# One of eight depthwise convolutions moved from VectorE to TensorE, and TensorE's queue reordered

### What does this kernel compute?

```python
x = conv2d(x, w0, b0)
qkv = conv2d(conv2d(x, wqkv), wdw, groups=3 * DIM, pad='SAME')   # wdw: 3x3, one filter per channel
q, k, v = jnp.split(qkv, 3, axis=1)                              # then (b, 8 heads, 16, 256)
q = q / jnp.maximum(jnp.linalg.norm(q, axis=-1, keepdims=True), 1e-12)
k = k / jnp.maximum(jnp.linalg.norm(k, axis=-1, keepdims=True), 1e-12)
...
attn = jnp.einsum('bhcn,bhdn->bhcd', q, k) * temperature
...      # all but the dynamic_k largest of each row are masked
attn = jax.nn.softmax(attn, axis=-1)
out = jnp.einsum('bhcd,bhdn->bhcn', attn, v) * (a1 + a2 + a3 + a4)
```

### What does the change do?

The convolution of k of chunk 3 is taken from VectorE and given to TensorE as nine matmuls with nine further diagonals, ahead of all other convolutions there; ScalarE copies its result into the place where VectorE wrote it. TensorE's transposes and scores of chunks 0 and 1, and ScalarE's copies of the transposes, stand earlier in their queues. The first hunk and the semaphores' names are cut.

```diff
@@ -244,6 +244,7 @@
 
 
         PROJ, Z, GN = (0, 1, 3, 2), 4, 5
+        KCONV = 5
         VCONV, SCORES, SPREAD, ATTENDED = (6, 7), (4, 5), (6, 7), (0, 3, 6, 7)
 
         LN_BANKS = (((1, 2, 0, 2), (4, 5, 0, 5), (6, 7, 0, 7), (0, 7, 0, 7)),
@@ -345,9 +346,11 @@
 
             pool.wait_ge(s_consts_in, 16)
             pool.wait_ge(s_vecs_in, 16)
-            for j in range(9):
-                w = V_WDW + 2 * 9 + j
-                nc.gpsimd.tensor_scalar(diag[:, j, :], ident, vecs[:, w:w + 1], 1.0, ALU.mult, ALU.mult).then_inc(s_diag, 1)
+            for t in (1, 2):
+                for j in range(9):
+                    w = V_WDW + t * 9 + j
+                    nc.gpsimd.tensor_scalar(diag[:, t - 1, j, :], ident, vecs[:, w:w + 1], 1.0, ALU.mult, ALU.mult)\
+                        .then_inc(s_diag, 1)
 
             pool.wait_ge(s_order_in, 16)
             tri = order[:, 0:HD * HD].unsqueeze(1).to_broadcast([P, BC, HD * HD])
@@ -432,7 +435,11 @@
 
             def norms(c):
 
-                act.wait_ge(s_taps, 18 * (c + 1))
+                if c < NC - 1:
+                    act.wait_ge(s_taps, 18 * (c + 1))
+                else:
+                    act.wait_ge(s_taps, 18 * c + 9)
+                    act.wait_ge(s_k, 1)
                 for b in range(c * BC, (c + 1) * BC):
                     for t in range(2):
                         nc.scalar.activation(squares_out[:, t, b * N:(b + 1) * N], batch_rows(t, b), ACT.Square,
@@ -454,14 +461,21 @@
                     act.wait_ge(s_tps, BC * c + j + 1)
                     nc.scalar.activation(qkt[:, i].rearrange("p a n -> p (a n)"), ps[:, i, :], ACT.Copy).then_inc(s_t, 1)
 
+            def keys_out(c):
+                act.wait_ge(s_kps, 1)
+                nc.scalar.activation(acc[:, 1, c * CHUNK_ROWS:(c + 1) * CHUNK_ROWS].rearrange("p (b r) w -> p b r w", b=BC)
+                                     [:, :, 0:IMG, :], ps[:, KCONV, :].rearrange("p (b r w) -> p b r w", b=BC, r=IMG),
+                                     ACT.Copy).then_inc(s_k, 1)
+
             norms(0)
+            keys_out(NC - 1)
             v_out(0)
+            qkt_out(0)
             norms(1)
             v_out(1)
-            qkt_out(0)
+            qkt_out(1)
             norms(2)
             v_out(2)
-            qkt_out(1)
             norms(3)
             nc.scalar.activation(touch[:, 0:1], eps[:, :], ACT.Exp)
             qkt_out(2)
@@ -730,16 +744,27 @@
                 pe.wait_ge(s_proj, 4 * c + 4)
                 if c == 0:
 
-                    pe.wait_ge(s_diag, 9)
+                    pe.wait_ge(s_diag, 18)
                     pe.wait_ge(s_fb, 1)
                 if c >= 2:
                     pe.wait_ge(s_v, c - 1)
                 for j in range(9):
                     start = c * CHUNK_ROWS * ROW + (j // 3) * ROW + j % 3
                     a = img[:, 2, start:start + CHUNK_ROWS * ROW].rearrange("p (b r w) -> p b r w", b=BC, r=IROWS)
-                    ins = nc.tensor.matmul(ps[:, VCONV[c % 2], :], diag[:, j, :], a[:, :, 0:IMG, 0:IMG], start=(j == 0),
+                    ins = nc.tensor.matmul(ps[:, VCONV[c % 2], :], diag[:, 1, j, :], a[:, :, 0:IMG, 0:IMG], start=(j == 0),
                                            stop=(j == 8))
                 ins.then_inc(s_vps, 1)
+
+            def key_conv(c):
+
+                pe.wait_ge(s_proj, 4 * c + 2)
+                pe.wait_ge(s_diag, 9)
+                for j in range(9):
+                    start = c * CHUNK_ROWS * ROW + (j // 3) * ROW + j % 3
+                    a = img[:, 1, start:start + CHUNK_ROWS * ROW].rearrange("p (b r w) -> p b r w", b=BC, r=IROWS)
+                    ins = nc.tensor.matmul(ps[:, KCONV, :], diag[:, 0, j, :], a[:, :, 0:IMG, 0:IMG], start=(j == 0),
+                                           stop=(j == 8))
+                ins.then_inc(s_kps, 1)
 
             def transposes(c):
 
@@ -761,6 +786,8 @@
 
                 if c == 0:
                     pe.wait_ge(s_z, NC)
+                if c == 1:
+                    pe.wait_ge(s_k, 1)
                 if c >= 2:
                     pe.wait_ge(s_a, c - 1)
                 for j in range(BC):
@@ -771,12 +798,13 @@
                                                start=(m == 0), stop=(m == 1))
                 ins.then_inc(s_aps, 1)
 
+            key_conv(NC - 1)
             vconv(0)
+            transposes(0)
             vconv(1)
-            transposes(0)
-            vconv(2)
             scores(0)
             transposes(1)
+            vconv(2)
             scores(1)
             transposes(2)
             scores(2)
@@ -1037,7 +1065,7 @@
                 rows = CHUNK_ROWS - 1
                 dve.wait_ge(s_proj, 4 * c + 2)
                 for j in range(9):
-                    for t in range(2):
+                    for t in range(2 if c < NC - 1 else 1):
                         a = tap(t, j, c * CHUNK_ROWS, rows)
                         o = acc[:, t, c * CHUNK_ROWS:c * CHUNK_ROWS + rows, :]
                         w = vecs[:, V_WDW + 9 * t + j:V_WDW + 9 * t + j + 1]
@@ -1045,7 +1073,7 @@
                             ins = nc.vector.tensor_scalar(o, a, w, None, ALU.mult)
                         else:
 
-                            dve.wait_ge(s_taps, c * 18 + 2 * (j - 1) + t + 1)
+                            dve.wait_ge(s_taps, c * 18 + (2 * (j - 1) + t + 1 if c < NC - 1 else j))
                             ins = nc.vector.scalar_tensor_tensor(o, a, w, o, ALU.mult, ALU.add)
                         ins.then_inc(s_taps, 1)
```

More of the change, by code:

```diff
@@ L139, in build @@
         v = take(T)
-        diag = take(9, P)
+        diag = take(2, 9, P)
         qkt = take(2 * BC, 4, P)
@@ L199, in build @@
         s_foldps, s_fw, s_fb = map(sem, ("fold_ps", "folded_weights", "folded_biases"))
-        s_pps, s_proj, s_zps, s_z, s_vps, s_v = map(sem, ("proj_ps", "proj_ready", "z_ps", "gate_summed", "vconv_ps", "v_ready"))
+        s_pps, s_proj, s_zps, s_z, s_vps, s_v, s_kps, s_k = map(sem, ("proj_ps", "proj_ready", "z_ps", "gate_summed", "vconv_ps", "v_ready", "kconv_ps", "k_ready"))
         s_sq, s_nsd, s_scaled, s_tps, s_t, s_aps, s_a = map(
```

### What did one profiled run look like?

One profiled execution on the slowest core, in us unless ns is written; L12 is line 12 of the kernel. 1 busy time (PEld: TensorE's weight loads), 2 busy tenths in 40 slices (PEclk: granted clock), 3 DMA queues, 4 the chain that ended last, 5 costly groups with the idle time before them and its releaser, 6 DMA issues.

```text
span 497.3 us, 3980 instructions
## 1 busy us (share of the span) xinstructions
PE 403.2 (81%) x1018; PEld 188.1 (38%) x1018; DVE 440.6 (89%) x557; ACT 373.7 (75%) x534; POOL 33.0 (7%) x37
## 2 busy tenths in 40 slices
PE   3999929398997599799999999964899956656574
PEld 2334525264582344344444444421344412212121
DVE  4999999663436899999999999999999999999996
ACT  1574343526366989998999989988998899989980
POOL 7000012022311200000000000000000000000000
PEclk9999968699887599999999999999899998898979
DMA  8500000000000000000000000000000000000000
GB/s 314 225 0 2 0 0 0 2 0 0 1 0 1 0 1 1 0 0 0 1 1 0 0 0 1 0 0 22 0 0 0 0 0 21 1 0 21 0 1 22
DMA packets 3200, 7.93 MB, mean 16 GB/s; under 512 B 368, under 2 KB 2672, under 8 KB 2928
## 3 DMA queue, kind: packets, MB, share of 16 engines
q1 hardware_dynamic: 2608, 7.08, 3.6%
q10 hardware_dynamic: 576, 0.66, 0.5%
HBM read 6.69 MB, written 1.05 MB: 16 GB/s over the span
## 4 chain that ended last, share of the span: by engine, by line
DVE 48%; PE 35%; issue 6%; ACT 6%; DVEq 2%; DMA 1%; SPq 0%; ACTq 0%
PE ps L929 13%; PE ps L957 12%; DVE arena L1240 10%; DVE arena L1238 10%; DVE arena L1049 9%; DVE arena L1255 6%; DVE arena L1257 3%; PE ps L837 2%; PE ps L856 2%; ACT x L599 2%; DVE arena L1232 2%; ACT arena L573 1%; DMA x<-in_x 1%; PE ps L316 1%; PE ps L800 1%
## 5 line engine op out<-in xcount | busy, mean ns | idle before, releaser
L957 PE MATMUL ps<-arena,w 128*128 128x512 f32 (+1 forms) x288 | 138.8, 631 | 46.3 <-DVE arena L1255 32.4
L957 PEld LDWEIGHTS ps<-arena,w 128*128 128x128 f32 x288 | 54.7, 198 | 129.9 <-issue 91.3
L572 ACT ACTIVATE arena<-arena 128x1024 f32<-128x1024 f32 x80 | 83.9, 1049 | 25.6 <-DVE arena L1232 23.8
L1240 DVE SCALAR_TENSOR_TENSOR arena<-arena,kn 128x1024 f32<-128x1024 f32 x80 | 102.9, 1286 | 0.0
L929 PE MATMUL ps<-arena,w 128*128 (+1 forms) x216 | 96.8, 610 | 5.9 <-ACT arena L642 3.5
L1238 DVE TENSOR_TENSOR arena<-arena 128x1024 f32<-128x1024 f32 x80 | 97.3, 1216 | 0.0
L573 ACT ACTIVATE arena<-arena,kn 128x1024 f32<-128x1024 f32 x80 | 90.7, 1134 | 0.0
L599 ACT ACTIVATE x<-arena,neg_knots 128x512 f32 (+1 forms) x128 | 84.4, 707 | 0.0
L1255 DVE SCALAR_TENSOR_TENSOR arena<-arena 128x1024 f32 (+1 forms) x60 | 73.2, 1220 | 3.2 <-DVE arena L1240 2.6
L929 PEld LDWEIGHTS ps<-arena,w 128*128 128x128 f32 x216 | 42.1, 195 | 60.5 <-issue 56.2
L1232 DVE TENSOR_SCALAR arena<-x,kn 128x1024 f32<-128x1024 f32 x60 | 48.3, 805 | 2.2 <-ACT x L599 2.2
(11 more groups left out here) (166 smaller groups left out, 354.3 us busy)
## 6 DMA issues: line engine op xcount, KB each, us to landing
w<-in_w SPq DMA_DIRECT2D x2, 2304.0 KB, 13.5
x<-in_x SPq DMA_DIRECT2D x4, 256.0 KB, 5.6
out<-t SPq DMA_DIRECT2D x4, 256.0 KB, 2.2
arena<-in_wa ACTq DMA_DIRECT2D x1, 288.0 KB, 5.3
arena<-in_wb SPq DMA_DIRECT2D x1, 256.0 KB, 6.5
consts<-in_consts ACTq DMA_DIRECT2D x1, 192.0 KB, 4.2
arena<-in_consts ACTq DMA_DIRECT2D x1, 136.0 KB, 6.8
vecs<-in_vecs ACTq DMA_DIRECT2D x1, 28.0 KB, 5.9
```

Source lines behind the costliest of these rows:

```text
L572: nc.scalar.activation(outer[:, g], neg[:, g], ACT.Square).then_inc(s_uv, 1)
L957: ins = nc.tensor.matmul(out_bank(c), w2[:, m, k, :], operand(n0 + m, k), start=(m == 0 and k == 0), stop=(m == MT - 1 and k == SLOTS - 1))
L1240: nc.vector.scalar_tensor_tensor(inner[:, g], neg[:, g], kn[:, 0:1], inner[:, g], ALU.add if g < NG - 1 else ALU.subtract, ALU.mult)\
```

### How fast was the old version?

| | us |
|---|---|
| median of 3 runs | 499.45 (499.2 to 499.54) |
| the profiled execution's own time | 499.08 |
| its span in the trace | 497.3 |
| busy: VectorE / TensorE / ScalarE / GpSimd | 440.6 / 403.2 / 373.7 / 33.0 |
| VectorE convolves, first tap to last | 19.05 to 70.11 |
| GpSimd makes the nine diagonals | 7.83 to 11.03 |
| VectorE normalizes the input (L1006) | 13.15 to 15.82 |
| VectorE's clamp of the norms (L1056), beside no GpSimd work | 0.16 |
| TensorE's next work after the four chunks (L791) starts | 95.47 |

### What was expected?

VectorE was taken to set the time up to about 70 us, then the norms behind TensorE's convolution and ScalarE's copy; a gain of 1.7 us from 499.45, with nothing to 0.3 us for the diagonals, gave 497.7 us, range 496.6 to 499.2.

### What happened to the run time?

New time over old: 0.9959, so close to no change.

The changed kernel takes 497.87 us (median of 7 runs, 496.69 to 498.15), the kernel before 499.52 us beside it (499.2 to 500.46). The ratio is 0.9959, with a 95% interval of 0.995 to 0.9969: 1.65 us less. The profiled execution of the changed kernel took 497.68 us, its span is 495.9 us.

What follows compares the result with a forecast made beforehand.

Steps and rivals of the forecast that it cites:

- VectorE's convolutions should end by about 65 us, and most of this should be lost: Up to about 70 us: nine taps of some 0.68 us leave VectorE, 5 us on paper; it then idles 3 to 4 us.
- TensorE has as much ahead of the transposes of chunk 1 as before: TensorE's queue: transposes start at 61.12, convolution reaches 70.06; ScalarE's copy (0.60) and 1.98 us put the norms at 72.64.
- The scaling of chunk 3 should end near 73.73 instead of 75.47, 1.7 us earlier: VectorE after the norms: 72.64 + 0.18 + 0.91 = 73.73, with the scores of chunk 0 already done, gaining 1.7 us.
- The shorter first operation: First operation of the scaling of chunk 3 on VectorE: 0.16 us expected instead of 1.23 beside GpSimd's masking.
- What follows should carry the gain to the end: After the scaling: a chain through VectorE and TensorE should carry the 1.7 us to the kernel's end.
- The nine further diagonals should cost nothing to 0.3 us: GpSimd, 11 to 14.2 us: about 3.2 us more work beside small VectorE operations and the normalization, costing nothing to 0.3 us.
- The strongest way to the other side: At VectorE's start: GpSimd's further diagonals stall it by their whole 3.2 us, giving 500.9 us; slower overall had chance 0.06.

### Why was the prediction right?

The prediction was 497.7 us against 499.45; measured were 497.87 against 499.52, a gain of 1.65 us where 1.7 were forecast.

The main cause: moving one of VectorE's eight convolutions to TensorE ends VectorE's taps 4.30 us earlier (65.81 instead of 70.11), but a convolution costs TensorE 7.9 us, and ScalarE takes the norms of the last chunk only behind a copy that waits for TensorE. The norms end at 72.30 us, before the change at 72.09, and VectorE idles 3.22 us for them. What was won is only that VectorE has masked the scores of chunk 0 by then instead of after it, 2.06 us at this place: the scaling of chunk 3 begins at 72.33 instead of 73.33, and its first operation no longer runs beside GpSimd's masking, which saves 1.06 us. That ScalarE's line behind TensorE holds the rest back is shown by one swap: with the norms ahead of that copy the kernel took 494.98 us, 2.89 us less again.

- *VectorE's convolutions should end by about 65 us, and most of this should be lost.* Right but for 0.8 us: they ended at 65.81. The taps of chunk 3 took 7.22 us instead of 12.29, the 5 us less that were forecast, but they began 0.77 us later (58.59 instead of 57.82), as VectorE's work did from the normalization of the input on (13.92 instead of 13.15). It cost nothing: VectorE still idled 3.22 us where 3 to 4 were forecast. With 1.56 us of further work put on VectorE in this place the kernel took 497.75 us, no more than without.
- *TensorE has as much ahead of the transposes of chunk 1 as before, so they start at 61.12 again and the norms end near 72.64.* Right within 0.4 us: 61.06 and 72.30. Of the surplus of 0.34 us, 0.26 came from adding durations end to end, where instructions overlap: the convolution began 0.88 us behind the start of the transposes, not 1.04, and the norms 0.50 us behind the start of the copy, not 0.60.
- *The scaling of chunk 3 should end near 73.73 instead of 75.47, 1.7 us earlier.* The mechanism was right, the size 0.3 us low: masking of the next scores began at 73.41, 2.06 us earlier. The 0.3 us are the norms' earlier end of the step above. The shorter first operation, the clamp of the norms, was forecast: it took 0.17 us instead of 1.23, which is 1.06 of the 2.06 us.
- *What follows should carry the gain to the end.* Roughly: 2.06 us became 1.94 us at the end of the ranking, 3.03 us behind the attended values, 1.54 us at the start of the spline stage and 1.4 us in the spans. TensorE's clock moved it both ways: the first attended values took 2.53 us instead of 3.62 at a mean granted clock of 0.75 instead of 0.50, the column sums of the attention scores 5.07 instead of 3.73 at 0.71 instead of 0.99. I had left the clock out; that the gain of the medians, 1.65 us, came so near to 1.7 is in part luck: the 0.3 us too little at the scaling and the 0.5 us lost behind it, in the two executions traced, cancel.
- *The nine further diagonals should cost nothing to 0.3 us.* At the end nothing shows: TensorE began its first convolution at 35.37 to 35.99 us in four executions with 18 diagonals, and at 35.61 and 36.05 in two with nine. VectorE was held up by more than I said: from its copy of the group means to the normalization it took 2.43 us beside nine diagonals and 2.79 to 3.04 us beside 18, 0.36 to 0.61 us. This lies in the time for which VectorE later idles; with the norms ahead of the copy VectorE does not idle there, so in that kernel the delay is not hidden. No run had the 18 diagonals without the moved convolution. The strongest way to the other side, that the nine further diagonals stall VectorE's start by their whole 3.2 us, did not come about.

The prediction took no gain or loss from the new order of the queues as such, beyond the place where the norms stand, and that was right too: the order alone gave 499.31 us (ratio 0.9997, 0.9987 to 1.0007), and the convolution moved without the new order 497.64 us, the same as with it.

The clamp beside GpSimd fits a rule of the Trainium skill (SBUF — State Buffer, section Who interferes with whom): VectorE's tensor_scalar in a two-port mode and its tensor_tensor with two SBUF inputs contend with GpSimd for a shared pair of SBUF ports, and whoever issues first has the pair for the whole instruction. The trace agrees: with the norms put first, GpSimd's masking ran from 68.17 to 69.47, the clamp that began at 68.26 ended at 69.50, while the tensor_tensor that had begun at 68.15, ahead of GpSimd, took its usual 0.19 us. The next such tensor_tensor, begun at 72.56 behind GpSimd's start at 72.51, took 1.26 us.

That one waiting copy holds the norms behind it also fits the Trainium skill (PSUM — Partial Sum Buffer, section Engine vs sequencer instructions), by which ScalarE's queue is strictly first in, first out. The trace agrees, with 5.27 us of waiting at the copy while the squares' inputs were ready from 65.81 us.

### What carries over to other kernels?

When work moves from the engine that binds a stage to another, write down for each engine what stands in its queue ahead of the result that the first engine needs next: the gain ends where that line ends, whatever was taken off. Then look for an instruction in that line that nobody waits for soon; here one swap of a copy and the norms was worth 2.89 us, more than the move itself (1.65 us). The swap was run only on top of the move; before it that copy was over at 61.03 us, long before the last tap at 70.11, so there it should have had nothing to bring. Order within the line was worth nothing here, where its total ahead of the awaited result stayed the same (497.64 us with the old order, 497.87 with the new).

### What was not expected of the hardware?

TensorE made good its late start. In the changed kernel its first projection began at 14.80 us instead of 14.03, but the first 12 matmuls, the waits between them included, took 7.45 us instead of 8.27, so the next step began at 22.17 instead of 22.23. Single weight loads of 128 x 128 took 0.34 us until about 17 us and 0.19 us from about 20 us in both traces, though the granted clock is listed as 1.00 from 9 to 19 us: the column does not show this slow stretch. Why it ended at nearly the same time in both was not tried.

A tap that waits for the tap just before it took 6.42 / 8 = 0.80 us, against 10.95 / 16 = 0.68 us where taps of q and k alternate. So half of the taps of chunk 3 took 65.81 - 58.59 = 7.22 us where all of them took 70.11 - 57.82 = 12.29. In the listing one convolution alone has no other work to put between its dependent steps; that this is what costs the 0.12 us per tap was not tried by itself.
